# Column totals of the second query weights: split in two halves on GpSimd and placed behind the eighth one-hot

**Trace summary.** The page is one execution under the profiler, slowest core; times in us unless marked ns, Lnnn a source line. Parts: engine busy times, 40 slices in busy tenths (PEclk is TensorE's granted clock), DMA queues, the critical chain, the costliest instruction groups (busy, mean ns, idle before and its releaser), DMA issues.

```text
span 257.2 us, 4769 instructions
## 1 busy us (share of the span) xinstructions
PE 210.5 (82%) x2047; PEld 131.9 (51%) x2047; DVE 199.0 (77%) x322; ACT 79.4 (31%) x123; POOL 55.6 (22%) x52
## 2 busy tenths in 40 slices
PE   0458999899989888998869983095999998897984
PEld 0233456654469665533644452095975444654561
DVE  2979998889998499799999999999982137851422
ACT  2699615100041957503881050000001023430010
POOL 4296430300000003009300029990001000000010
PEclk9999997999997799999999998568599999999999
DMA  5999999940000059991299966300049100000002
GB/s 184 418 410 402 378 411 322 384 180 3 0 1 3 12 166 297 307 339 36 98 417 393 398 257 238 163 5 3 5 168 413 76 0 0 4 3 3 0 0 82
DMA packets 16866, 44.88 MB, mean 174 GB/s; under 512 B 1795, under 2 KB 7045, under 8 KB 15822
## 3 DMA queue, kind: packets, MB, share of 16 engines
q1 hardware_dynamic: 16550, 43.91, 46.7%
q10 hardware_dynamic: 296, 0.67, 0.7%
HBM read 43.99 MB, written 0.59 MB: 173 GB/s over the span
## 4 chain that ended last, share of the span: by engine, by line
DVE 45%; PE 43%; ACT 6%; issue 3%; DMA 1%; POOL 1%; POOLq 0%; SPq 0%; DVEq 0%
PE banks L383 7%; PE banks L509 6%; DVE knn_d L1017 6%; PE banks L438 6%; DVE idx L1012 5%; DVE idx L1025 5%; DVE v L1008 4%; DVE v L1021 4%; DVE ring L1063 3%; PE banks L322 3%; DVE are L1063 3%; PE banks L352 2%; ACT ard L779 2%; PE banks L316 2%; PE banks L725 2%
## 5 line engine op out<-in xcount | busy, mean ns | idle before, releaser
L1376 POOL TENSOR_SCALAR veps<-mv 128x1 f32<-128x1 f32 x6 | 1.6, 267 | 160.4 <-DVE mv L988 60.2
L509 PE MATMUL banks<-are,xnT 128*128 128x256 f32 (+1 forms) x64 | 21.9, 493 | 0.7 <-ACT xnT L875 0.7
L1008 DVE MAX8 v<-banks 128x8 f32<-128x1024 f32 x16 | 19.5, 1217 | 2.2 <-PE banks L316 2.2
L1021 DVE MAX8 v<-knn_d 128x8 f32<-128x1024 f32 x16 | 19.6, 1227 | 0.5
L725 PE MATMUL banks<-tpart,are 128*128 128x32 bf16 x384 | 10.6, 188 | 11.5 <-DVE tpart L1271 8.8
L1012 DVE FIND_INDEX8 idx<-v,banks 128x8 uint32<-128x1024 f32 x16 | 19.6, 1223 | 0.0
L1025 DVE FIND_INDEX8 idx<-v,knn_d 128x8 uint32<-128x1024 f32 x16 | 19.5, 1218 | 0.0
L1017 DVE MATCH_REPLACE8 knn_d<-v,banks 128x1024 f32<-128x1024 f32 x16 | 19.4, 1213 | 0.0
L316 PE MATMUL banks<-knn_rows 24*128 24x512 bf16 x32 | 11.1, 431 | 8.5 <-DVE knn_d L1017 6.9
L1407 POOL TENSOR_TENSOR bufY<-bufY,ard 128x1024 f32<-128x1024 f32 x6 | 17.0, 2834 | 0.5
L1395 POOL TENSOR_SCALAR arc<-bufZ 128x2048 bf16<-128x2048 uint8 (+1 forms) x9 | 15.4, 1708 | 8.0 <-ACT bufZ L756 7.6
(11 more groups left out here) (214 smaller groups left out, 390.3 us busy)
## 6 DMA issues: line engine op xcount, KB each, us to landing
ring<-in_ctx SPq DMA_DIRECT2D x4, 1024.0 KB, 8.1
are<-in_L_attn_wq SPq DMA_DIRECT2D x1, 4096.0 KB, 24.5
ring<-in_L_ffn_A SPq DMA_DIRECT2D x4, 1024.0 KB, 14.1
are<-lo_scratch SPq DMA_DIRECT2D x4, 1024.0 KB, 8.3
ard<-in_L_attn_Wq SPq DMA_DIRECT2D x1, 4096.0 KB, 21.4
ring<-lo_scratch SPq DMA_DIRECT2D x4, 1024.0 KB, 4.5
arc<-in_L_attn_Wo SPq DMA_DIRECT2D x1, 4096.0 KB, 13.9
ard<-in_ctx SPq DMA_DIRECT2D x3, 1024.0 KB, 14.9
```

The costliest lines, as they stand in the source:

```text
L509: m = mm(qkv_out[g], xnTk[:, k, :], w(k), start=False, stop=(k == KT - 1))
L1008: v.max(v8[:, 0, :], dist_of(t)[:, :]).then_inc(sem("max_done"), 1)
L1021: v.max(v8[:, 1, :], knn_d[:, :]).then_inc(sem("max_done"), 1)
```

**Timings so far.**

| what | value |
|---|---|
| median of three runs | 259.85 us |
| the profiled execution's own time | 259.26 us |
| its span | 257.2 us |
| PE busy | 210.5 us (82%) |
| VectorE (DVE) busy | 199.0 us (77%) |
| GpSimd (POOL) busy | 55.6 us (22%) |
| scaled selector, line 1263, 128x8, starts at 153.78 us | 2.30 us |
| first query total, line 1407, starts at 153.73 us | 2.33 us |
| last gather product, line 725, ends at | 190.35 us |
| bn_aggr of the fourth norm, line 1298, starts at | 195.69 us |

**Task.**

```python
x = x + _L0_ffn_ref(_layernorm(x, axis=-1), ...)
x = x + _L1_xattn_ref(ctx_4096, _layernorm(x, axis=-1), affine_w, affine_b)
x = x + _L1_attn_ref(_layernorm(x, axis=-1), Wq, Wk, Wv, Wo)
x = x + _L1_ffn_ref(_layernorm(x, axis=-1), ...)

# _L1_xattn_ref(xyz, feat, affine_w, affine_b)
xy = xyz[:, 0:2, :]
pdist = sq[:, None, :] - 2.0 * jnp.einsum('bcn,bcm->bnm', xy, xy) + sq[:, :, None]
idx = jax.lax.top_k(-pdist, K)[1]                                   # K = 16
gathered = jnp.take_along_axis(feat, idx.reshape(Bn, Nn * K)[:, None, :], axis=2)
out = jnp.einsum('bkm,k->bm', gathered.reshape(Bn, K, Nn * Fd), affine_w) + affine_b[0]

# _L1_attn_ref(X, Wq, Wk, Wv, Wo)
Q = apply_rope((X @ Wq).reshape(Bs, Ts, H, dh))
K = apply_rope((X @ Wk).reshape(Bs, Ts, Hkv, dh))
V = (X @ Wv).reshape(Bs, Ts, Hkv, dh)
# causal softmax attention, then @ Wo

# _layernorm(x)
return (x - mean(x)) / jnp.sqrt(var(x) + eps)
```

**Patch.** GpSimd forms the totals of the query weights in two calls of 512 columns each, where it had one of 1024. The first call waits for all eight one-hots; `power(4)`, the deviation of the fourth norm, comes between the two. TensorE waits for the second half of the totals before it takes the mean from the second half of the queries. The sums are the same numbers in the same order.

```diff
@@ second_attention(), TensorE
                 scores(0)
                 scores(1)
                 project("q1", (5, 7))
+                pe.wait_ge(sem("wsum_ready"), 3)
                 take_mean("q1", "q_filled")
                 probs_transposed(0)
@@ GpSimd
             power(3)
             pool.wait_ge(sem("ld_wq"), 32)
             pool.wait_ge(sem("f1_filled"), 5)
-            column_totals(Wq1, HALF)
+            pool.wait_ge(sem("onehot_ready"), PAIRS)
+            column_totals(Wq1[:, :, 0:HALF], HALF)
             power(4)
+            column_totals(Wq1[:, :, HALF:D], 2 * HALF)
             power(5)
```

**Effect.** Change in run time: -3.2%.

The changed kernel took 252.73 us (median of four runs, 251.17 to 256.14) beside 260.13 us of the kernel before (259.8 to 261.89): a ratio of 0.968, 95% interval 0.960 to 0.976. It is faster by 7.4 us by the medians and by 8.3 us by the ratio, and its times spread over 5 us where those of the kernel before lay within 2.1. The execution that was profiled is the longest of the four, 256.14 us with a span of 254.4 (the time in which the profile saw the engines at work), so it is compared with the kernel before stretch by stretch. The ratios here leave out some executions at a lower clock; the medians and ranges hold all runs.

What follows compares the result with a forecast made beforehand. From 153.7 to 190.4 us VectorE, then TensorE's gather, set the end; the gather ending near 178.2 instead of 190.35 takes 12.1 us off: 259.85 - 12.1 gives 247.8 us, range 246.3 to 251.5.

Steps and rivals of the forecast that it cites:

- turns lost to GpSimd's column totals: VectorE between 153.7 and 174 us: operations stretched beside seven GpSimd additions; without them the gather starts at 157.0, not 166.9.
- The slack of the two halves: Query totals behind the eighth one-hot: halves ready at 178 and about 194 us, readers at about 194 and 203.
- The feared rival: Totals beside picks and rope: waiting out additions costs picks 5 us, rope and deviation 4, clock 4; 261 us, slower 0.03.
- the gather of four double pairs at 5.3 us: TensorE's gather, started at 157.0 us without the 2.7 us gap, ends near 178.2 instead of 190.35.
- everything behind the gather was moved as it stood: Kernel behind the gather's end, 190.35 us before: the whole 12.1 us saved there was taken off the total time.
- a cold clock: Behind the rope and deviation chain: 4 us more, counted only in the 261 us slower case, slower 0.03.

**Why the direction was right and the size too large.**

**The main cause of the gain: GpSimd's additions no longer stand beside VectorE's operations.** The prediction took VectorE's long operations between 153.7 and 174 us for turns lost to GpSimd's column totals, and this was right. With the totals behind the eighth one-hot, the scaled selector takes 0.23 us instead of 2.30, the three masks 0.69 (2.83), the first one-hot 1.28 (3.36), the last step of the table 0.23 (2.41), and the gather starts 3.30 us behind the selector instead of 13.09 (3.30, 4.10 and 3.41 us in three profiles). With additions of half the length at the old place it started 7.70 us behind it, and the selector took 1.23 us beside an addition of 1.26. With the totals in one piece at the new place the gather started after 3.30 us again and the kernel took 253.6 us, beside 252.7 and 252.9 us (two medians) with the halves. So the place is what counts, and not the split.

The Trainium skill, "SBUF — State Buffer", section "SBUF: two separate sides", says that GpSimd and some forms of VectorE operations take one pair of ports in turns, each holding it for a whole instruction. The rows agree: an operation of 8 columns lasts as long as the addition beside it, while the predicated copies into PSUM keep their 2.4 us for three beside the additions at 173 to 183 us. The kernel before shows the same parting within the table's own steps, all beside additions: the two that read PSUM took 0.21 and 0.23 us, the two that read only SBUF 1.82 and 2.41.

**The slack of the two halves was judged rightly.** The totals started at 173.2 us in the profile and not near 169, since the eighth one-hot waited for its row, and the slack took that up. The prediction had the first half ready before the deviation of the fourth norm is asked for, and the readers on TensorE later still. In the profile the first half ended at 182.6 us, the deviation was asked for at 186.8, the first reader came at 196.85 and the second, which needs the half that was added from 187.7 to 197.1, at 206.93. The feared rival, that each predicated copy and each rope operation would wait out an addition (261 us in all), did not come: only the rotation table of 64 columns did, 1.25 us for 0.25, off the path.

**The first term that failed: the gather of four double pairs at 5.3 us, 21.2 us in all.** It took 22.6, 24.7 and 26.3 us in three profiles of the changed kernel, and without its idles put down to issue (1.9, 3.8 and 5.4 us) 20.7 to 20.9. So the pace of the products was right, and idle in a gather that was reckoned dense is what the term lacked. The pace was taken from a gather that ran from 166.9 us on, when the transfers of the low bits were over (8 GB/s and less from 166 us on). Started 7.3 to 11.5 us earlier, the gather runs while DMA still spreads the last rows of low bits over the partitions, and its instructions come late: idles of 0.35 to 2.89 us in these profiles, put down to issue, 127 or 128 products (with their weight loads about 256 instructions) apart. With the last two groups of rows neither written out nor spread (a kernel that leaves out part of the index data) such idles came to 0.5 us in all, the gather took 21.0 us, and the kernel 249.3 us. TensorE's instruction queue moves 0.26 MB in 16 packets, 16 KB each, one for each such step (the page counts 4092 TensorE instructions, 256 for a packet), and the records of these packets show the delay: all idles of this kind in the gathers of the nine profiles of changed kernels end 1.2 to 1.5 us after such a packet has ended. Ahead of the three longest (2.12 and 2.89 us in one profile of the changed kernel, 2.10 us in one with idle products further back) the packet began within 0.01 us of the end of the last packet of the row being spread. So instructions come late where their packet has to let a row's packets go first.

The Trainium skill, "Runtime: NRT & Kernel Launch", section "Instruction fetch mechanics", has instructions arrive in blocks of 256 by DMA, and calls the cost of crossing a block mostly hidden. The spacing agrees; the cost does not for a dense run of short instructions beside transfers: up to 2.89 us at one such step here.

**The second term that failed: everything behind the gather was moved as it stood.** The sum assumed that the part of the kernel from 190 us on would keep its length. In the three profiles the 23.3 us from the last rope addition to the end of the output projection became 29.5, 27.9 and 27.9, because TensorE's granted clock fell to 0.50 (1.2 GHz) behind a stretch in which the engine was busy 2.18 of 4 us. With idle products in those waits, three profiles out of three kept 1.00 and 23.3 us; without them five of seven fell. The prediction had a cold clock only in its sentence on the slower side, at 4 us, near the 4.6 to 6.2 measured, and gave it no weight in the sum. What stays open is why the kernel before, with the same 2.18 of 4 us, kept its clock in its profile, and so did the kernel with the first half at the old place. The kernel before does not always keep it everywhere: the mean granted clock of its executions goes from 0.953 (a span of 255.1 us) over 0.940 (257.2, the profiled one) to 0.915 and 0.91 (263.2 and 265.0), but no profile tells where the longer ones lost it. So the runs show the clock kept where the half-idle stretch is filled, and do not show that the fall follows from the change. One of the nine executions of the changed kernel, the one with the highest mean clock (0.965), took 248.01 us, so the forecast time is within its reach. The Trainium skill, "TensorE: Matmul & The Clock Gate", section "What's actually happening", says that the chip watches activity in windows that run free of the kernel's start, so that the same kernel's clock steps differ between executions; the three profiles of the changed kernel agree with that: the clock fell 0.9, 1.6 and 1.4 us behind the start of the last rope addition.

**The two account for most of the miss.** In the profiled execution the span is 254.4 us against 245.1 from the sum (257.2 - 12.1): 1.6 us were lost ahead of the selector, 1.5 at and in the gather, 6.2 in the attention. The first of these is put down to chance: profiles of the changed kernel, with and without idle products further back, have the selector start anywhere from 151.6 to 155.5 us (153.8 before), though nothing ahead of it was changed, and what sets that is open. With the late rows left out and idle products in the waits of the attention the kernel took 246.05 us, all four runs within 1 us, where the sum had promised 247.8; its gather ended at 177.6 us (178.2 forecast) and its span was 244.5 (245.1). Leaving out the late rows may save a little besides the stalls, and these runs were made on another chip, on which the kernel before was as short as 257.1 us, so the two numbers need not be equal. The forecast's mechanism holds once these two charges are off. The range, up to 251.5 us, was too narrow for a change that moves a long dense stretch of TensorE into transfers and shifts all waits behind it.

**What to carry to other kernels.**

Where small VectorE operations on the path last just as long as a GpSimd operation beside them, move the GpSimd work behind the last of them; splitting it matters less than its place. When a dense run of short TensorE instructions is pulled forward, look at what the DMA engines do in its new place, since the instructions themselves come over them: here TensorE stood for up to 2.89 us since a packet of instructions had to let a row of 1 MB go first. And when a path is moved, do not carry over the length of the part behind it where TensorE has half-idle waits at full clock: fill them, or allow for the lower level in the range.

**What the runs showed of the hardware that was not expected.**

- Late instructions held up TensorE for up to 2.89 us at one step of 128 products, always at the same places (behind product 147, 275, 402, 530 or 657 of 768), while rows were being spread by DMA; with the late rows left out for at most 0.4 us. At the idles of 2.12 and 2.89 us the packet of 16 KB itself took 0.93 us; it was its start that came late, and TensorE went on 1.4 us after its end.
- The pace of the gather's products hardly depended on the granted clock: 192 of them, each with its own weights, took 5.30 us at 0.50 (180 to 185 us of the kernel before) and 4.98 at 0.95 (185 to 190 us), 27.6 and 25.9 ns each.
- The chain that ended last named the last row of low bits in the changed kernel for 5.56 us (its writing out) and 7.35 us (its spreading), 5% of the span, and the eighth one-hot waited 2.80 us for it; yet TensorE was delayed by 0.15 us at most, since its own work ended at 175.92 and it went on at 176.07. A chain through a near tie tells little of what removing its link would save.
